# Edge tables copied in DRAM, and VectorE's table work moved between two groups of moments

## The diff under test

The three tables in DRAM are copied directly from the inputs, with the padding written from two small tiles; only the destinations are also loaded into SBUF, and the wait for them no longer covers the other tables. VectorE makes the list of visits first, then the moments of 16 tiles, then splits the attributes and makes positions, keys, masks and columns and splits the edge weights, and then takes the moments of the other 33 tiles. The rows of edge weights are stored last by the sync engine. TensorE turns the positions before it turns and folds the node weights.

```diff
--- before.py
+++ after.py
@@ -38,6 +38,7 @@
 EROWS = EP * ER
 EFULL = E // (ER * EW)
 EREST = E - EFULL * ER * EW
+SPARE = EROWS * EW - E
 PB = 8
 NBATCH = -(-(EROWS + NT - 1) // PB)
 W = NBATCH * PB
@@ -138,8 +139,9 @@
     with ExitStack() as ctx:
         sb, ps, sem = allocators(nc, ctx)
         dst_in = sb("dst_in", [EP, ER * EW], I32)
-        src_in = sb("src_in", [EP, ER * EW], I32)
-        ea_in = sb("ea_in", [P, ER * EW * 3])
+        no_node = sb("no_such_node", [1, SPARE], I32)
+        no_edge = sb("no_edge", [1, 3 * SPARE])
+        ea_in = sb("ea_rest", [P, WC * 3 * EW])
         iota_i = sb("iota_i", [P, WPAD], I32)
         nt_row = sb("nt_row", [1, WPAD], I32)
         words_f = sb("words_f", [1, WPAD // 4])
@@ -170,7 +172,7 @@
         nobody = sb("nobody", [1, 2])
         first_local = sb("first_local_sb", [P, 2 * WC])
         src_f = ea_g[:, :, EW:2 * EW]
-        ea_rest = ea_in[:, 0:WC * 3 * EW].rearrange("p (c f e) -> p c f e", c=WC, f=3)
+        ea_rest = ea_in[:, :].rearrange("p (c f e) -> p c f e", c=WC, f=3)
         ea_parts = sb("ea_parts", [P, WC, 3, 3, EW], BF16)
         ew_t = sb("ew_t", [3, C])
         ew_rest = sb("ew_rest", [3, C])
@@ -215,28 +217,18 @@
         @block.sync
         def _(sp):
             with nc.allow_non_contiguous_dma("a small weight and a short list are read across"):
+                full = EFULL * ER * EW
+                sp.wait_ge(padded, 1)
+                sp.dma_start(dst_in[0:EFULL, :], k.dst[0:full].rearrange("(p n) -> p n", p=EFULL)).then_inc(edges_in, 16)
+                sp.dma_start(dst_in[EFULL:EFULL + 1, 0:EREST], k.dst[full:E].rearrange("(a n) -> a n", a=1)).then_inc(edges_in, 16)
+                sp.wait_ge(padded, 3)
+                for out, src, w, pad in ((k.ea_rows, k.edge_attr.rearrange("e f -> (e f)"), 3, no_edge[:, 0:3 * SPARE]),
+                                         (k.dst_rows, k.dst, 1, no_node[:, :]), (k.src_rows, k.src, 1, no_edge[:, 0:SPARE].bitcast(I32))):
+                    flat = out.rearrange("r e -> (r e)")
+                    sp.dma_start(flat[0:E * w].rearrange("(p n) -> p n", p=125), src.rearrange("(p n) -> p n", p=125)).then_inc(tables_out, 16)
+                    sp.dma_start(flat[E * w:EROWS * EW * w].rearrange("(a n) -> a n", a=1), pad).then_inc(tables_out, 16)
                 sp.dma_start(ew_t[:, :], k.edge_W.rearrange("c f -> f c")).then_inc(edge_w_in, 16)
                 sp.dma_start(eb_in[:, :], k.edge_b.rearrange("(a c) -> a c", a=1)).then_inc(edge_w_in, 16)
-                sp.wait_ge(padded, 3)
-                full = EFULL * ER * EW
-                for buf, src, w in ((dst_in, k.dst, 1), (src_in, k.src, 1),
-                                    (ea_in, k.edge_attr.rearrange("e f -> (e f)"), 3)):
-                    sp.dma_start(buf[0:EFULL, :], src[0:full * w].rearrange("(p n) -> p n", p=EFULL)).then_inc(edges_in, 16)
-                    sp.dma_start(buf[EFULL:EFULL + 1, 0:EREST * w],
-                                 src[full * w:E * w].rearrange("(a n) -> a n", a=1)).then_inc(edges_in, 16)
-                sp.wait_ge(edges_in, 96)
-                for buf, out in ((dst_in, k.dst_rows), (src_in, k.src_rows), (ea_in, k.ea_rows)):
-                    sp.dma_start(out.rearrange("(p r) e -> p (r e)", r=ER), buf[0:EP, :]).then_inc(tables_out, 16)
-                sp.wait_ge(w_split, 2)
-                sp.dma_start(k.ew_rows.rearrange("j f c -> f j c"), ew_parts[:, :, :]).then_inc(w_out, 16)
-                sp.dma_start(k.eb_rows.rearrange("(a j) c -> a j c", a=1), eb_parts[:, :, :]).then_inc(w_out, 16)
-                sp.wait_ge(w_out, 32)
-                sp.wait_ge(enc_cleared, 1)
-                for j in range(3):
-                    for f in range(3):
-                        r = 9 * j + 3 * f
-                        sp.dma_start(k.enc_w[r:r + 3, :], k.ew_rows[j, f:f + 1, :].to_broadcast([3, C])).then_inc(w_rows, 16)
-                sp.dma_start(k.enc_w[27:30, :], k.eb_rows[:, :]).then_inc(w_rows, 16)
                 sp.wait_ge(et_ready, 1)
                 sp.dma_start(k.nt_list.rearrange("(c p) -> p c", p=P), nt_i[:, :]).then_inc(nt_out, 16)
                 sp.wait_ge(nt_out, 16)
@@ -255,6 +247,16 @@
                 sp.dma_start(k.end_keys[0:1, :], nobody[:, :]).then_inc(vt_out, 16)
                 sp.dma_start(k.first_local.rearrange("(c p h) -> p c h", p=P, h=2),
                              first_local[:, :].rearrange("p (c h) -> p c h", h=2)).then_inc(vt_out, 16)
+                sp.wait_ge(w_split, 2)
+                sp.dma_start(k.ew_rows.rearrange("j f c -> f j c"), ew_parts[:, :, :]).then_inc(w_out, 16)
+                sp.dma_start(k.eb_rows.rearrange("(a j) c -> a j c", a=1), eb_parts[:, :, :]).then_inc(w_out, 16)
+                sp.wait_ge(w_out, 32)
+                sp.wait_ge(enc_cleared, 1)
+                for j in range(3):
+                    for f in range(3):
+                        r = 9 * j + 3 * f
+                        sp.dma_start(k.enc_w[r:r + 3, :], k.ew_rows[j, f:f + 1, :].to_broadcast([3, C])).then_inc(w_rows, 16)
+                sp.dma_start(k.enc_w[27:30, :], k.eb_rows[:, :]).then_inc(w_rows, 16)
                 sp.wait_ge(w_rows, 160)
                 sp.wait_ge(row_in, 16)
                 sp.wait_ge(vt_out, 16 * (5 + WC))
@@ -263,10 +265,10 @@
         def _(pool):
             link = chain(pool, pool_step)
             nc.gpsimd.memset(dst_in[:, :], NOWHERE).then_inc(padded, 1)
+            nc.gpsimd.memset(no_node[:, :], NOWHERE).then_inc(padded, 1)
+            nc.gpsimd.memset(no_edge[:, :], 0.0).then_inc(padded, 1)
             nc.gpsimd.memset(k.enc_w[:, :], 0.0).then_inc(enc_cleared, 1)
             nc.gpsimd.memset(k.x_res[:, NT - 1, :], 0.0).then_inc(x_pad, 1)
-            nc.gpsimd.memset(src_in[:, :], 0).then_inc(padded, 1)
-            nc.gpsimd.memset(ea_in[0:EP, :], 0.0).then_inc(padded, 1)
             nc.gpsimd.memset(ones_b[:, :], 1.0).then_inc(iotas, 1)
             link(nc.gpsimd.iota(iota_i[:, :], [[1, WPAD]], 0, 0))
             nc.gpsimd.tensor_copy(iota_v[:, :], iota_i[:, :]).then_inc(iotas, 1)
@@ -283,7 +285,7 @@
             nc.gpsimd.affine_select(out=a_mask[:, :, :], in_=a_mask[:, :, :], compare_op=ALU.is_ge, fill=0.0, base=D - 1,
                                     pattern=[[-P, 2], [D, H]], channel_multiplier=-1).then_inc(mask_ready, 1)
             pool.wait_ge(et_ready, 1)
-            pool.wait_ge(tables_out, 48)
+            pool.wait_ge(tables_out, 96)
             for n, out, rows in ((2, ea_g, k.ea_rows), (0, dst_g, k.dst_rows), (1, src_g, k.src_rows)):
                 for c in range(WC):
                     pool.indirect_dma_start(out[:, c, :], None, rows[:, :],
@@ -319,12 +321,6 @@
             link = chain(dve, dve_step)
 
             link(nc.vector.memset(nobody[:, :], -5.0))
-            dve.wait_ge(edge_w_in, 32)
-            for full, rest, parts in ((ew_t, ew_rest, ew_parts), (eb_in, eb_rest, eb_parts)):
-                link(nc.vector.tensor_copy(parts[:, 0, :], full[:, :]))
-                link(nc.vector.tensor_tensor(rest[:, :], full[:, :], parts[:, 0, :], ALU.subtract))
-                link(nc.vector.tensor_copy(parts[:, 1, :], rest[:, :]))
-                nc.vector.tensor_tensor(parts[:, 2, :], rest[:, :], parts[:, 1, :], ALU.subtract).then_inc(w_split, 1)
 
             def measured(first, last):
                 for t in range(first, last):
@@ -332,8 +328,7 @@
                         dve.wait_ge(x_in[t // 8], 16)
                     nc.vector.bn_stats(stats[:, t, :], k.x_res[:, t, :]).then_inc(stat_steps, 1)
 
-            measured(0, 16)
-            dve.wait_ge(edges_in, 96)
+            dve.wait_ge(edges_in, 32)
             dve.wait_ge(iotas, 6)
             link(nc.vector.tensor_scalar(last_tile[:, :], dst_in[:, :].rearrange("p (r e) -> p r e", r=ER)[:, :, EW - 1],
                                          7, None, ALU.arith_shift_right))
@@ -356,6 +351,55 @@
             link(nc.vector.tensor_scalar(nt_base[:, :], nt_f[:, :], float(P), None, ALU.mult))
             nc.vector.tensor_copy(nt_i[:, :], nt_f[:, :]).then_inc(et_ready, 1)
 
+            measured(0, 16)
+            dve.wait_ge(gathered[2], 16 * WC)
+            ea_v = ea_g[:, :, :].rearrange("p c (e f) -> p c f e", f=3)
+            link(nc.vector.tensor_copy(ea_parts[:, :, :, 0, :], ea_v))
+            link(nc.vector.tensor_tensor(ea_rest, ea_v, ea_parts[:, :, :, 0, :], ALU.subtract))
+            link(nc.vector.tensor_copy(ea_parts[:, :, :, 1, :], ea_rest))
+            nc.vector.tensor_tensor(ea_parts[:, :, :, 2, :], ea_rest, ea_parts[:, :, :, 1, :],
+                                    ALU.subtract).then_inc(parts_ready, 1)
+            dve.wait_ge(gathered[0], 16 * WC)
+            for c in range(WC):
+                link(nc.vector.tensor_scalar(local[:, c, :], dst_g[:, c, :], nt_base[:, c:c + 1], None, ALU.subtract))
```

(96 more changed lines are left out.)

## What the kernel has to compute

```python
x = normal((6250, 256)); src, dst = int32 (100000,), sorted by dst; edge_attr = normal((100000, 3))
xn = _layernorm(x)
h = (xn @ W.T).reshape(n, H, D)                    # H = 8, D = 32
alpha = einsum(h[src], a_src) + einsum(h[dst], a_dst)
enc = relu(edge_attr @ edge_W.T + edge_b).reshape(-1, H, D)
alpha = leaky_relu(alpha + sum(enc * h[dst], axis=-1))
attn = softmax of alpha over the edges of one dst
gnn = segment_sum(h[src] * attn, dst) + bias
x = x + gnn + linear_attention(xn)
x = x + mixture_of_experts(_layernorm(x))
```

## Baseline

| | before |
|---|---|
| time, median of 3 runs | 2510.48 us (2509.55 to 2510.61) |
| time of the profiled execution | 2511.46 us |
| its span | 2509.7 us |
| PE, DVE, ACT, POOL busy over the span | 86%, 71%, 52%, 50% |
| mean granted TensorE clock | 0.966 |
| DMA, mean | 147 GB/s |

### One profiled run, no edit

The page is one execution under the profiler, slowest core; times in us unless marked ns, Lnnn a source line. Parts: engine busy times, 40 slices in busy tenths (PEclk is TensorE's granted clock), DMA queues, the critical chain, the costliest instruction groups (busy, mean ns, idle before and its releaser), DMA issues. The chain is left out here.

```text
span 2509.7 us, 57350 instructions
## 1 busy us (share of the span) xinstructions
PE 2147.1 (86%) x12949; PEld 1707.6 (68%) x12950; DVE 1775.8 (71%) x3745; ACT 1311.9 (52%) x3517; POOL 1249.1 (50%) x1418
## 2 busy tenths in 40 slices
PE   0297767999899989998899897878999999999994
PEld 0265535666666666666666665467999999999993
DVE  4688968999899989999899897783444444444441
ACT  0165636676677766776677676533334334334331
POOL 3022017777777777777677671153333333343341
PEclk9999888999999999999999999889999999999997
DMA  8234038777777777777677772971222222222224
GB/s 219 68 141 142 4 129 242 225 226 228 216 229 225 220 213 209 223 226 223 197 222 229 234 222 61 309 245 30 37 38 35 37 38 35 37 36 37 37 37 116
DMA packets 231482, 368.84 MB, mean 147 GB/s; under 512 B 48204, under 2 KB 177608, under 8 KB 230819
## 3 DMA queue, kind: packets, MB, share of 16 engines
q0 software_dynamic: 64912, 161.90, 26.4%
q1 hardware_dynamic: 158551, 195.25, 25.0%
q10 hardware_dynamic: 7788, 9.19, 1.3%
HBM read 310.65 MB, written 61.96 MB: 148 GB/s over the span
## 5 line engine op out<-in xcount | busy, mean ns | idle before, releaser
L757 POOL DMA_INDIRECT rows<-h_rows,row_idx x880 | 839.1, 954 | 307.3 <-issue 275.5
L930 PE MATMUL ps_sum<-weighted,onehot_f 128*128 128x264 f32 x1760 | 445.2, 396 | 0.3
L1960 PE MATMUL e_ps_ht<-e_rows_t,w_now 128*128 128x128 f32 x3360 | 394.3, 276 | 0.0
L915 PE MATMUL ps_hd<-hd,onehot 128*128 128x264 bf16 x2640 | 378.9, 281 | 11.2 <-DMA hd<-hd_part_rows 5.3
L1960 PEld LDWEIGHTS e_ps_ht<-e_rows_t,w_now 128*128 128x128 f32 x3360 | 385.4, 193 | 0.1
L930 PEld LDWEIGHTS ps_sum<-weighted,onehot_f 128*128 128x128 f32 x1760 | 317.7, 191 | 91.3 <-ACT arena L832 43.1
L1969 PE MATMUL e_ps_y<-arena,hidden_t 128*128 x1680 | 379.8, 379 | 0.0
L1924 POOL DMA_INDIRECT node_out<-e_out,node_row x105 | 168.9, 1608 | 391.2 <-DVE e_out L2073 374.5
L782 ACT ACTIVATE enc<-ps_enc 128x512 f32<-128x512 f32 x440 | 261.2, 594 | 179.5 <-PE ps_enc L902 178.2
L1969 PEld LDWEIGHTS e_ps_y<-arena,hidden_t 128*128 128x128 f32 x1680 | 311.3, 190 | 38.0
L1019 DVE TENSOR_TENSOR prod<-enc,ps_hd 128x528 f32<-128x528 f32 x440 | 289.3, 696 | 25.0 <-PE ps_hd L915 23.3
(11 more groups left out here) (368 smaller groups left out, 2872.5 us busy)
## 6 DMA issues: line engine op xcount, KB each, us to landing
hd<-hd_part_rows SPq DMA_DIRECT2D x440, 198.0 KB
loc_row<-local_rows SPq DMA_DIRECT2D x110, 256.0 KB
w_raw<-in_W SPq DMA_DIRECT2D x16, 1024.0 KB
rows<-h_rows,row_idx POOLq DMA_INDIRECT x880
hd_part_rows<-h_parts SPq DMA_DIRECT2D x49, 198.0 KB, 2.0
h_rows<-h_row SPq DMA_DIRECT2D x49, 136.0 KB, 1.7
base_rows<-base_ring SPq DMA_DIRECT2D x49, 128.0 KB, 1.7
g_base<-base_rows SPq DMA_DIRECT2D x7, 896.0 KB
```

Source lines behind the costliest of these rows:

```text
L757: pool.indirect_dma_start(rows[s][:, v, :], None, k.h_rows[:, :], bass.IndirectOffsetOnAxis(ap=src_idx[s][:, v:v + 1], axis=0)).then_inc(r ...
L915: last = nc.tensor.matmul(ps_hd[:, 2 * (p % 2) + v, 0:ROW], onehot[half][:, c:c + P], hd[p % 4][:, i * ROW:(i + 1) * ROW], start=i == 0, s ...
L930: last = nc.tensor.matmul(ps_sum[p % 2][:, 0:ROW], onehot_f[:, b, :], weighted[:, b, :], start=v == 0, stop=v == 1 and p % 2 == 0)
L1960: last = nc.tensor.matmul(ps_ht[n][:, m * P:(m + 1) * P], w1[s][:, 2 * a + n, m * P:(m + 1) * P], rows_t[s][:, a * P:(a + 1) * P], start=a ...
```

## A guess before measuring

VectorE's in-order chain was taken to bound the table stage: attributes at 38.5, chain to 92.5, barrier 1.2, end at 93.7 in place of 111.4 us. Saving 17.7 us with later stages only shifted gave 2492.8 us, range 2486 to 2501.

## Measured

New time over old: 0.992, so faster.

| | before | after |
|---|---|---|
| time, median of 4 runs | 2510.55 us (2509.55 to 2512.33) | 2492.19 us (2487.63 to 2493.20) |
| ratio | | 0.992, 95% interval 0.9907 to 0.9932 |
| time of the profiled execution | 2511.46 us | 2493.20 us |
| its span | 2509.7 us | 2491.5 us |
| mean granted TensorE clock | 0.966 | 0.958 |

The changed kernel is 18.4 us faster by the medians. Its slices of the page (each 62.3 us, in tenths busy) differ in the first two: VectorE is busier, and the clock of TensorE shows a 7.

The account below looks back on a forecast made before the run.

Parts of the forecast that it names:

- That the stage is bound by VectorE's chain, and only idle time is gained: Table stage: VectorE (DVE) sets its end; its work is not reduced, only idle time and the store tail are gained.
- The first fetch at 26 us (22 to 33): GpSimd's first fetch in the table stage, 45.45 before: copies issued at about 6 us, one leg taking 20.9 us.
- A nearly gapless chain of 54.0 us from the attributes on: VectorE from attributes at 38.5 to 92.5: split to copies 32.5, edge weights 3.0, 33 moments 11.1, tail 7.4 us.
- The stores of the masks hidden, only the barrier behind VectorE: End of table stage: mask stores lie under the moments; only the 1.2 us barrier follows, where stores and barrier took 9.28.
- Edge weights last: Table stage: the edge-weight rows, stored about 19 us ahead of the end, should just fit.
- The stage at 93.7, later stages only shifted: Table stage ends at 93.7 in place of 111.4 us, 17.7 us less; later stages keep their length.
- The rival that the copy crawls beside x: DRAM-to-DRAM copies slow beside x, fetch after 50 us, stage ends near 118, kernel 2517 us; slower was given 0.02.

## Afterwards

### Why the prediction was right, and where its steps missed

**The main cause.** The kernel was predicted at 2492.8 us and took 2492.2. What made it faster is that the edge tables are copied inside DRAM in one leg, in place of two legs through SBUF. With the copy alone (with its smaller fills and the wait for the destinations only), every order as before, the table stage ended at 93.8 us in place of 111.4 and the kernel took 2493.9 us (ratio 0.9937, interval 0.992 to 0.9953). The earlier fetch by GpSimd plays no part in this: in neither of these two kernels does VectorE wait for the fetched attributes. Its wait of 10.25 us for the last table to be loaded went, and its waits for x fell from 13.5 to 5.2 us. The wait for the destinations alone, without the copy, was not run with the old order; since VectorE's last wait there is for x (8.61 us, at 61.86), behind the list, it could hardly have moved the end, but that is argued. In the new order the split stands right behind the fetch, and there the fetch counts. With the orders alone it went out at 45.1 us, VectorE waited 12.05 us for the attributes, the stage ended at 112.7 and the kernel took 2514.3 us; with the copy beside it the fetch went out at 18.6 us and the wait was 3.84. Both together end the stage at 89.0: the order adds 4.8 us to the copy's 17.6, and only on top of it. These 4.8 us are seen in the stage alone, as the intervals of the two times overlap (0.992 to 0.9953, and 0.9907 to 0.9932). Sending the tables through SBUF again, with the new order, its fills, and the list of visits still early, gave 109.6 and 2508.5 us; GpSimd fills of some 6 us put back ahead of the copy gave 88.6 and 2489.5 us.

**That the stage is bound by VectorE's chain, and only idle time is gained: right.** VectorE's busy time in the stage was 60.2 us before and 60.0 after, while the stage shrank from 111.4 to 89.0.

**The first fetch at 26 us (22 to 33): too late.** It came at 18.61. (Its own terms, 6 and 20.9 us, add up to 26.9.) The failed term is the duration of one leg. It was taken as the 20.9 us that the load into SBUF had taken beside x (10.6 to 31.5), but the copy inside DRAM needed 13.4 us (5.25 to 18.61), and 12.0 us when it was issued 6.7 us later. The legs through SBUF took 16.9 and 14.7 us even with the destinations sent ahead. Whether DRAM to DRAM as such or the shape makes the difference (125 pieces of 9.6 KB in place of 55 rows of 21.5 KB for the attributes) was not tried.

**A nearly gapless chain of 54.0 us from the attributes on: missed by a wait.** From the split at 30.25 to the last reciprocal's end at 87.8 it took 57.6 us. The summed work was right; a wait of 2.2 us for TensorE's transposes went, because keys and masks now lie between, and one of 5.9 us for the fetch of the sources came (54.0 − 2.2 + 5.9 = 57.7). Why the sources came late is told below. This wait is also why the early fetch paid only in part: with GpSimd's fills put back, the fetch went out 5.4 us later (23.96), the wait for sources vanished, and the stage ended at 88.6, no later.

**Why the sources came late: two parts, their shares open.** First, GpSimd spent 2.4, 5.8 and 3.8 us on issuing the last three fetches in place of 0.95 each. Busy transfers do not explain this: with the tables through SBUF again three of them took 2.8, 5.8 and 3.8 us, though all of x had been issued by 41.8 us and only 30 GB/s moved between 55 and 60. Nor does the number of fetches in the queue: there the ninth to eleventh were slow and the twelfth took 1.17 us, in the changed kernel the tenth to twelfth. What fits is VectorE's split of the attributes, four operations over 11.7 us. In all six kernels with slow issues it runs beside them, and the first slow one is issued within 0.5 us of its start; in the kernel before and in that with the copy alone it begins after the last fetch, VectorE takes moments beside the fetches, and all twelve issues take 0.94 to 1.19 us. In the changed kernel the issue of 5.8 us ends at 38.63, just behind the split's third operation (38.52). No experiment moved the split alone, so this rests on what coincides. Second, in the changed kernel the last fetch ended its issue at 42.73 and VectorE had the sources at 50.7, 8.0 us later; with the fills put back this took at most 2.2 us (47.77 to 49.95). The DMA rows show x, the list's 2 KB store in tiny pieces (18.1 us to land) and other fetches on the engines shortly before; that these hold the sources back is argued, not tested.

**The stores of the masks hidden, only the barrier behind VectorE: right.** Its idle time before the next stage fell from 9.28 to 1.26 us. With keys and masks made last again the stage ended at 98.0, 9.0 us later, and the kernel took 2498.9 us. That is more than the 4.8 us by which the new order as a whole shortens the stage: with the stores not hidden it ends later than with the old order (98.0 against 93.8).

**Edge weights last: fits, but gains nothing.** Their rows were stored in time. With them first again the stage ended at 86.3, 2.7 us earlier, since VectorE took up the sources at 50.9 in place of 50.7, no later to speak of, and 2.8 us less work lay behind that point.

**The stage at 93.7, later stages only shifted: two misses of opposite sign.** The stage ended at 89.0, 4.7 us earlier than predicted, and in the profiled execution the rest was 4.2 us longer than before. So the total agrees partly by chance. The rest of the kernel measured 2395.6 to 2405.0 us over eight profiles with the same code behind the stage but for one wait, with 2398.3 before, so no share of the 4.2 us can be put on the change; nor is it excluded, as the medians leave room for some microseconds. It stays open.

**The rival that the copy crawls beside x: wrong.** With x loading, the stretch from 10 to 15 us moved 429 GB/s, and the copy also made x come sooner: in the kernel with the copy alone the last piece of x was issued by 29.4 us in place of 45.0, and in the changed kernel by 37.5. Over all eight kernels it was 29.4 to 39.0 us with the copy in DRAM and 41.8 to 45.0 through SBUF. The Trainium skill (DMA: Bandwidth & Descriptors, "Issuing engines are not separate DMA queues") says that transfers run on the same 16 DMA engines whichever engine issues them. The trace agrees: taking a leg off the sync engine's queue shortened the issue on the scalar engine's.

**Not weighed in the prediction:** the diff also drops ScalarE's wait for the ones at the start of the node rows. Its first operation began 1.54 us into that stage in place of 1.95, which is 0.4 us.

### What to carry to other kernels

Data that only pass through SBUF on the way from DRAM to DRAM should be copied directly, and a leg that is taken away frees the transfers beside it as well. A new order of an engine that works in program order pays when its inputs arrive early; test the two parts alone and together, since here 17.6 and −1.3 us made 22.4. When the first input comes much earlier, look for the next one in line: beyond some point the fetch of the attributes no longer set the end, the one of the sources did. And look at what VectorE runs while GpSimd issues fetches: beside the split three issues took 12.0 us in place of 2.85, beside the moments none was slow.

### What the runs showed of the hardware beside this

TensorE's granted clock was 1.00 all through the first stage of the kernel before, though the engine was busy for only 7.10 of 111.38 us. In the changed kernel eighteen transposes in a row end at 55.6 us, and the clock fell from full (2.4 GHz) to half (1.2 GHz) at about 59, to come back near 96, some 5 us after the first transposes of the node rows. Windows of the changed kernel:

```profile
58.00:60.00 2.00, 0.00 (x0) 0.00 (x0) 1.97 (x2) 0.00 (x0) 0.00 (x0) 0.73 0.39 123
60.00:62.00 2.00, 0.00 (x0) 0.00 (x0) 1.84 (x4) 0.00 (x0) 0.00 (x0) 0.50 0.01 3
...
94.99:96.99 2.00, 2.00 (x7) 1.17 (x6) 1.70 (x6) 0.02 (x1) 0.74 (x2) 0.63 0.01 4
96.99:98.99 2.00, 2.00 (x9) 1.42 (x9) 0.79 (x4) 1.62 (x4) 0.14 (x1) 1.00 0.49 170
```

With the orders alone the same eighteen transposes stood between 75 and 85 us, and the clock stayed at full through the idle time behind them:

```profile
75.00:85.00 10.00, 4.10 (x18) 3.70 (x18) 9.39 (x15) 0.00 (x0) 0.00 (x0) 1.00 0.31 89
85.00:95.00 10.00, 0.00 (x0) 0.00 (x0) 9.38 (x25) 0.00 (x0) 0.00 (x0) 1.00 0.28 81
```

What makes the difference was not found. The Trainium skill (TensorE: Matmul & The Clock Gate, Part 1) calls half rate the default state, which activity releases. The rows of the changed kernel from 59 us on agree; an idle engine at full clock from the start of the program on does not, and the measurement decides. No cost is visible here: the node rows took 128.4 us, and 127.7 to 129.3 in the three experiments that entered them at full clock (orders alone, copy alone, through SBUF).
